# First group of a graph-attention kernel taken by pairs of graphs instead of by input chunks

### What does this kernel compute?

```python
q = (x @ Wq.T).reshape(B, N, NUM_HEADS, HEAD)      # B, N, HIDDEN = 64, 128, 384; HEAD = 32
k = (x @ Wk.T).reshape(B, N, NUM_HEADS, HEAD)
v = (x @ Wv.T + bv).reshape(B, N, NUM_HEADS, HEAD)
a = jnp.einsum('bnhd,bmhd->bhnm', q, k) * SCALE + encoding_bias[:, None, :, :]   # encoding_bias = adj
pad_mask = jnp.all(a == 0, axis=-1)
a = jnp.where(pad_mask[..., None], -jnp.inf, a)
a = jnp.nan_to_num(jax.nn.softmax(a, axis=-1))
o = jnp.einsum('bhnm,bmhd->bnhd', a, v).reshape(B, N, HIDDEN)
out = layernorm(x + o @ Wo.T + bo)
```

### Which lines change?

In the first group the input comes in two halves of two graphs each (all features) in place of three feature chunks, and so does the adjacency. Keys, queries and scores of the first chunk are computed for one pair and then for the other; the second pair's products go to the third projection bank and to the bank of the values' product. ScalarE, not VectorE, rounds the second part of the keys' weight, and its scaling of the second part of the queries' weight moves behind the first exponentials. The first pass of the next keys' product goes ahead of the second pair's scores.

```diff
             load_weight("k", W_PARTS[0], w_first_loaded["k"])
-            for kc in range(NC):
-                if kc == 2:
+            for i in range(2):
+                if i == 1:
                     load_weight("q", W_PARTS[0], w_first_loaded["q"])
-                sp.dma_start(xT_raw[:, kc], xT[0:1, :, kc].rearrange("o p n -> (o p) n")).then_inc(xT_chunk_loaded[kc], 16)
-            load_adj(0)
+                if i == 1:
+                    load_adj_pair(0)
+                sp.dma_start(xT_raw[:, :, PAIRS[i]], xT[0:1, :, :, PAIRS[i]].rearrange("o p c n -> (o p) c n")) \
+                    .then_inc(xT_pair_loaded[i], 16)
+            load_adj_pair(1)
...
             def first_group():
                 scale_queries_weight(0)
-                copy_qk(0, 0)
-                copy_qk(0, 1)
+                first_pair_copy(0)
+                first_pair_copy(1)
+                second_pair_copy(0)
+                high_keys_weight()
+                second_pair_copy(1)
+                exp_unit(0, 0, False)
                 scale_queries_weight(1)
-                exp_unit(0, 0, False)
                 round_weight("v")
...
             def first_group():
-                high_keys_weight(0)
+                high_keys_weight()
+                low_keys_weight(0)
                 first_xT_hi(0)
-                low_keys_weight(0)
                 first_low_xT(0)
+                low_queries_weight(0)
                 first_xT_hi(1)
                 first_low_xT(1)
-                low_queries_weight(0)
-                first_xT_hi(2)
-                first_low_xT(2)
-                high_keys_weight(1)
+
+                dve.wait_ge(first_pair_scores, 1)
+                dve.wait_ge(neg_adj_done, 2)
+                minus_logits(0, 0)
+                minus_logits(0, 1)
                 low_keys_weight(1)
-
                 logits_waits(0, 0)
-                minus_logits(0, 0)
-                low_queries_weight(1)
-                minus_logits(0, 1)
                 minus_logits(0, 2)
                 minus_logits(0, 3)
+                low_queries_weight(1)
...
+            def first_product(i, pair, passes=range(3)):
+
+                w, cols, nodes = "kq"[i], slice(0, P), PAIRS[pair]
+                bank = (ps_proj + [ps_oT])[2 * pair + i]
+                parts = ((w_hi[w], xT_hi), (w_lo[w], xT_hi), (w_hi[w], xT_lo))
+                done = (w_hi_done[w], w_lo_done[w])
+                for n in passes:
+                    if n < 2:
+                        pe.wait_ge(done[n], 1)
+                    pe.wait_ge((xT_hi_done, xT_hi_done, xT_lo_done)[n], 1 + 2 * pair)
+                    for kc in range(NC):
+                        last = pe.matmul(bank[:, nodes], parts[n][0][:, kc, cols], parts[n][1][:, kc, nodes],
+                                         start=(n == 0 and kc == 0), stop=(n == 2 and kc == NC - 1))
+                if 2 in passes:
+                    last.then_inc((first_pair_product, qk_product)[pair], 1)
+
+            def first_scores(pair):
+                for b in (2 * pair, 2 * pair + 1):
+                    nodes = slice(b * N, (b + 1) * N)
+                    for h in range(HC):
+                        head = slice(h * HD, (h + 1) * HD)
+                        last = pe.matmul(ps_scores[h][:, nodes], q_sb[head, 0, nodes], k_sb[head, 0, nodes],
+                                         start=True, stop=True)
+                last.then_inc((first_pair_scores, scores_done)[pair], 1)
...
                 for _ in range(FILL):
                     pe.matmul(ps_scores[0][:, 0:N], zeros[:], zeros[:], start=True, stop=True)
-                first_product(0, 1)
                 first_product(1, 0)
+                first_product(0, 1, passes=(0, 1))
+                pe.wait_ge(first_pair_copied, 2)
+                first_scores(0)
+                first_product(0, 1, passes=(2,))
                 first_product(1, 1)
-                first_product(0, 2)
-                first_product(1, 2)
-
-                scores(0, 0, False)
+
+                pe.wait_ge(w_hi_done["k"], 2)
+                project_qk(0, 2, passes=(0,))
+
+                pe.wait_ge(logits_done, 2)
+                pe.wait_ge(qk_copied, 2)
+                first_scores(1)
                 pe.wait_ge(w_lo_done["k"], 2)
-                project_qk(0, 2)
+                project_qk(0, 2, passes=(1, 2))
                 pe.wait_ge(w_hi_done["q"], 2)
                 project_qk(0, 3)
                 project_qk(0, 4)
```

More of the change, by code:

```diff
@@ L104, in graph_attention @@
         xT_loaded = sem("xT_loaded")
-        xT_chunk_loaded = [sem(f"xT_chunk_loaded{kc}") for kc in range(NC)]
+        PAIRS = (slice(0, GB * N // 2), slice(GB * N // 2, GB * N))
+        xT_pair_loaded = [sem(f"xT_pair_loaded{i}") for i in range(2)]
+        adj_pair_loaded = sem("adj_pair_loaded")
+        first_pair_product = sem("first_pair_product")
+        first_pair_copied = sem("first_pair_copied")
+        first_pair_scores = sem("first_pair_scores")
         x_loaded = sem("x_loaded")
@@ L176, in load_x, with load_adj_pair @@
                 sp.dma_start(x_rows[:], x[bass.ds(g * GB, GB)].rearrange("b n d -> n b d")).then_inc(x_loaded, 16)
+            def load_adj_pair(i):
+                pair = slice(2 * i, 2 * i + 2)
+                sp.dma_start(adj_raw[:, pair], adj[pair].rearrange("b n m -> n b m")) \
+                    .then_inc((adj_pair_loaded, adj_loaded)[i], 16)
             w_dram = {"k": wkT, "q": wqT, "v": wvT, "o": woT}
@@ L239, in negate_adj @@
                 nc.gpsimd.tensor_tensor(neg_adj[:, b], zeros[:], adj_raw[:, b], ALU.subtract).then_inc(neg_adj_done, 1)
+            pool.wait_ge(adj_pair_loaded, 16)
+            negate_adj(0, 0)
+            negate_adj(0, 1)
             pool.wait_ge(adj_loaded, 16)
-            for b in range(GB):
-                negate_adj(0, b)
+            negate_adj(0, 2)
+            negate_adj(0, 3)
             def low_weight(w):
@@ L368, in first_round_xT, with first_pair_copy, second_pair_copy, high_keys_weight @@
                 nc.scalar.copy(xT_hi[:, kc], xT_raw[:, kc]).then_inc(xT_hi_done, 1)
+            def first_pair_copy(i):
+                act.wait_ge(first_pair_product, i + 1)
+                nc.scalar.copy((k_sb, q_sb)[i][:, 0, PAIRS[0]], ps_proj[i][:, PAIRS[0]]).then_inc(first_pair_copied, 1)
+            def second_pair_copy(i):
+                act.wait_ge(qk_product, i + 1)
+                nc.scalar.copy((k_sb, q_sb)[i][:, 0, PAIRS[1]], (ps_proj[2], ps_oT)[i][:, PAIRS[1]]).then_inc(qk_copied, 1)
+            def high_keys_weight():
+                act.wait_ge(w_loaded["k"], 16)
+                nc.scalar.copy(w_hi["k"][:, :, W_PARTS[1]], w_raw["k"][:, :, W_PARTS[1]]).then_inc(w_hi_done["k"], 1)
             def first_group():
                 scale_queries_weight(0)
-                copy_qk(0, 0)
-                copy_qk(0, 1)
+                first_pair_copy(0)
[4 more added lines that the diff above has]
+                exp_unit(0, 0, False)
                 scale_queries_weight(1)
-                exp_unit(0, 0, False)
                 round_weight("v")
@@ L437, in _, with first_xT_hi, high_keys_weight @@
         def _(dve):
[L438 to L444, removed]
+            def first_xT_hi(i):
+                dve.wait_ge(xT_pair_loaded[i], 16)
+                nc.vector.tensor_copy(xT_hi[:, :, PAIRS[i]], xT_raw[:, :, PAIRS[i]]).then_inc(xT_hi_done, 1 + i)
+            def high_keys_weight():
+                dve.wait_ge(w_first_loaded["k"], 16)
+                nc.vector.tensor_copy(w_hi["k"][:, :, W_PARTS[0]], w_raw["k"][:, :, W_PARTS[0]]).then_inc(w_hi_done["k"], 1)
             def low_keys_weight(n):
@@ L611, in end, with first_low_xT @@
                 last_layer_norms(g)
[L613 to L616, removed]
+            def first_low_xT(i):
+                dve.wait_ge(xT_hi_done, 1 + 2 * i)
+                nc.vector.tensor_tensor(xT_lo[:, :, PAIRS[i]], xT_raw[:, :, PAIRS[i]], xT_hi[:, :, PAIRS[i]].bitcast(F32),
+                                        ALU.subtract).then_inc(xT_lo_done, 1 + i)
             def first_group():
-                high_keys_weight(0)
+                high_keys_weight()
+                low_keys_weight(0)
                 first_xT_hi(0)
-                low_keys_weight(0)
                 first_low_xT(0)
+                low_queries_weight(0)
                 first_xT_hi(1)
                 first_low_xT(1)
-                low_queries_weight(0)
-                first_xT_hi(2)
-                first_low_xT(2)
-                high_keys_weight(1)
+                dve.wait_ge(first_pair_scores, 1)
+                dve.wait_ge(neg_adj_done, 2)
+                minus_logits(0, 0)
+                minus_logits(0, 1)
                 low_keys_weight(1)
                 logits_waits(0, 0)
-                minus_logits(0, 0)
-                low_queries_weight(1)
-                minus_logits(0, 1)
                 minus_logits(0, 2)
```

(1 more changed line is left out.)

### What did one profiled run look like?

The page is one execution under the profiler, slowest core; times in us unless marked ns, Lnnn a source line. Parts: engine busy times, 40 slices in busy tenths (PEclk is TensorE's granted clock), DMA queues, the critical chain, the costliest instruction groups (busy, mean ns, idle before and its releaser), DMA issues.

```text
span 616.3 us, 19104 instructions
## 1 busy us (share of the span) xinstructions
PE 605.4 (98%) x5882; PEld 533.6 (87%) x5882; DVE 560.7 (91%) x2578; ACT 474.0 (77%) x1877; POOL 371.6 (60%) x392
## 2 busy tenths in 40 slices
PE   8989999999999999999999999999999999999995
PEld 7867989889898988989889898898989889898895
DVE  5998998999899999999999989998999999999997
ACT  3988786887868877787787868877688777877891
POOL 1675674757657466583756747466574665837752
PEclk9999999999999999999999999999999999999999
DMA  8220031311303131031310313113031310313102
GB/s 280 88 71 2 5 118 54 120 51 47 123 1 119 51 102 69 0 119 51 119 51 3 116 50 119 51 49 122 0 119 51 108 62 0 119 51 103 53 2 103
DMA packets 30695, 44.99 MB, mean 73 GB/s; under 512 B 1232, under 2 KB 28368, under 8 KB 30672
## 3 DMA queue, kind: packets, MB, share of 16 engines
q1 hardware_dynamic: 30672, 44.70, 21.2%
HBM read 32.11 MB, written 12.58 MB: 73 GB/s over the span
## 4 chain that ended last, share of the span: by engine, by line
PE 93%; DVE 4%; ACT 2%; issue 1%; POOLq 0%; POOL 0%; DVEq 0%
PE ps_proj L772 30%; PE ps_proj L792 17%; PE ps_proj L782 16%; PE ps_scores L817 13%; PE ps_scores L808 8%; PE ps_oT L829 8%; DVE neg_logits L467 2%; ACT probs L338 1%; PE ps_scores L883 1%; DVE row_scale L502 1%; DVE abs_max L475 0%; DVE v L517 0%; ACT q_sb L348 0%; PE ps_proj L750 0%; PE ps_proj L752 0%
## 5 line engine op out<-in xcount | busy, mean ns | idle before, releaser
L338 ACT ACTIVATE probs<-neg_logits,neg_max 128x128 f32<-128x128 f32 x768 | 300.2, 403 | 96.1 <-DVE neg_max L467 96.1
L265 POOL TENSOR_TENSOR probs<-probs,row_scale 128x512 f32<-128x512 f32 x192 | 204.0, 1066 | 218.6 <-DVE row_scale L488 210.6
L467 DVE CUSTOM_DVE_ANT_0 neg_logits<-ps_scores,neg_adj 128x128 f32<-128x128 f32 x768 | 166.0, 286 | 1.1 <-PE ps_scores L808 0.8
L338 ACT ACTIVATION_READ_ACCUMULATOR probs<-neg_logits,neg_max 128x1 f32 x768 | 153.4, 200 | 0.0
L475 DVE TENSOR_REDUCE abs_max<-neg_logits 128x4 f32<-128x512 f32 x192 | 126.2, 676 | 0.0
L354 ACT COPY probs_T<-ps_scores 128x512 f32<-128x512 f32 x189 | 96.9, 600 | 16.4 <-PE ps_scores L817 16.4
L817 PE MATMUL ps_scores<-ident,probs 128*128 128x128 f32 x768 | 91.9, 273 | 1.6 <-DVE neg_max L467 1.6
L817 PEld LDWEIGHTS ps_scores<-ident,probs 128*128 128x128 f32 x768 | 86.4, 141 | 5.8 <-DVE neg_max L467 2.7
L792 PE MATMUL ps_proj<-wo_hi,oT_hi 128*128 128x384 f32 x189 | 65.9, 349 | 0.0
L467 DVE DVE_READ_ACCUMULATOR2_ANT neg_max<- 128x1 f32 x768 | 64.1, 84 | 0.0
L792 PE MATMUL ps_proj<-wo_hi,oT_lo 128*128 128x384 f32 x189 | 64.0, 338 | 0.0
(11 more groups left out here) (82 smaller groups left out, 1054.6 us busy)
## 6 DMA issues: line engine op xcount, KB each, us to landing
xT_raw<-in_xT SPq DMA_DIRECT2D x15, 768.0 KB, 5.6
x_rows<-in_x SPq DMA_DIRECT2D x15, 768.0 KB, 4.5
out<-y SPq DMA_DIRECT2D x15, 768.0 KB, 3.6
adj_raw<-in_adj SPq DMA_DIRECT2D x16, 256.0 KB, 3.7
xT_raw<-in_xT SPq DMA_DIRECT2D x3, 256.0 KB, 4.3
x_last<-in_x SPq DMA_DIRECT2D x1, 768.0 KB, 6.1
out<-y_last SPq DMA_DIRECT2D x4, 192.0 KB, 2.0
wv_raw<-in_wvT SPq DMA_DIRECT2D x1, 576.0 KB, 7.8
```

The source lines that it names most:

```text
L265: nc.gpsimd.tensor_tensor(e, e, row_scale[:, u % E_RING].unsqueeze(2).to_broadcast([P, HC, N]), ALU.mult).then_inc(probs_scaled, 1)
L338: last = nc.scalar.activation(probs[:, r, h], neg_logits[:, u % A_RING, h], ACT.Exp, scale=-1.0, bias=neg_max[:, r, h:h + 1], accum_out=ex ...
L467: last = nc.vector.tensor_tensor_reduce(out=neg_logits[:, u % A_RING, h], in0=ps_scores[h][:, b * N:(b + 1) * N], in1=neg_adj[:, b], scale ...
```

### How fast was the old version?

| what | value |
|---|---|
| median of 3 runs | 618.64 us |
| the profiled execution, its own time | 618.2 us |
| its span in the profile | 616.3 us |
| TensorE matmul busy | 605.4 us, 98% |
| VectorE busy | 560.7 us, 91% |
| ScalarE busy | 474.0 us, 77% |
| GpSimd busy | 371.6 us, 60% |
| chain that ended last | TensorE 93%, VectorE 4%, ScalarE 2% |
| granted TensorE clock | 0.998 of full speed |

### What was predicted before the run?

VectorE was taken to bound the first 23 us, through its second-chunk logits start at 23.13 us. Starting at about 22.85 us instead would bring 0.3 us to the end: 618.64 - 0.3 = 618.3 us, range 617.1 to 619.3.

### Faster or slower?

Change in run time: +0.3%.

| | kernel before | changed kernel |
|---|---|---|
| median of 9 executions | 618.33 us (617.78 to 618.82) | 619.57 us (619.17 to 620.94) |
| profiled execution, own time | 618.2 us | 619.17 us |
| its span | 616.3 us | 617.4 us |

The changed kernel is slower: the ratio is 1.003 with a 95% interval of 1.0022 to 1.0038, 1.4 to 2.3 us; the medians are 1.24 us apart. Its nine executions fall in two clusters, five at 619.17 to 619.57 us and four at 620.74 to 620.94 us; those of the kernel before lie in one. The profiled execution is of the lower cluster.

A forecast was written before the change was run, and what follows sets the result against it.

The forecast's parts named there:

- Only the start of the second chunk's logits can reach the end: VectorE's second chunk of logits, starting at 23.13 us: only an earlier or later start there was said to change the kernel's end.
- The first pair's scores are out at about 10.4 us and the first exponential starts near 12.4 us: First chunk: scores for one pair at 10.4 us, where all four graphs ended at 12.69; first exponential 1.3 us earlier than 13.72.
- TensorE gains nothing, and at about 13.3 us has done what it had done before by then: TensorE after the second pair's scores, at about 13.3 us: claimed level with its earlier progress, neither ahead nor behind.
- It then waits some 0.5 us for the later weights: TensorE after about 13.3 us: claimed wait of some 0.5 us for weights now prepared later.
- The second scores end near 22.8 us: Second chunk's scores on TensorE: claimed to end near 22.8 us, not 22.37 us, with VectorE starting at about 22.85 us.
- the slack that the prediction itself had put at 0.76 us: Time between the end of the second chunk's scores (22.37 us) and VectorE's start on its logits (23.13 us).
- The last exponential of the chunk gains 0.45 us: ScalarE's last first-chunk exponential, ending at 22.51 us before: claimed about 0.45 us earlier, most of the 1.3 us given back.
- The way to the other side: half-width products cost more than half: Products by pairs clearly above half cost and growing weight waits: second scores 1.3 us late, about 619.2 us; slower given 0.12.

### Why was the prediction wrong?

The forecast was 618.3 us, a gain of 0.3 us with a range of 617.1 to 619.3 us; measured were 619.57 us against 618.33 us, a loss.

**The main cause: TensorE reaches the second chunk's scores 1.84 us late (23.04 us, not 21.20 us). Its first product starts 1.19 us later, because the first piece of the input is now half of it and not a third, and behind that it waits for two weights that ScalarE and VectorE now prepare later.** Some 0.7 us of this is free, since VectorE would have been ready only later anyway; the other 1.15 us is VectorE's later start (24.28, not 23.13 us) and reaches the end of the kernel whole: from that start to the end, eight profiled executions, of the two kernels and five variants of them, take 593.1 to 593.2 us. That lateness of the scores suffices was shown by putting 1.8 us of idle products before them in the kernel before and changing nothing else: 619.24 us against 618.22 us. What the order of the weights costs was shown, with the clock held up by a longer warm-up in both, by putting both weights early: 619.47 us became 618.32 us, 0.10 us from the kernel before. The scores were then still 0.99 us late in the profiled execution, 0.3 us beyond the free part. The other half, the old input with the new order of the weights, was not run; by the sum (1.84 - 1.19 = 0.65 us) it would have stayed within the free part, which is an estimate.

**The second cause, not foreseen at all: the clock.** 8 of 15 executions of the changed kernel took 1.3 us longer still than the other seven (620.7 us and above). In the one that was profiled TensorE stood idle for 1.57 us between its warm-up and the first product, and its granted clock was then 0.58 and 0.57 from 8 to 12 us, which alone made the first scores 1.54 us later. With four more warm-up products, all eleven executions lay at 619.12 to 619.79 us, and with both weights early as well, eleven more at 618.0 to 618.52 us; both were run on another chip than the repetition with the short warm-up (the kernel before took 618.22 us on each), so it is not shown that the chip has no part in it. Whether the length of the gap decides, or the moment at which the clock had risen in the warm-up, was not separated. The Trainium skill, on the page "TensorE: Matmul & The Clock Gate", section "What's actually happening", says that the array's clock has two levels, 1.2 and 2.4 GHz, that the low one is the default and that activity releases it. The trace agrees: in the long execution the granted clock was 0.50 from 9 to 11 us and 1.00 from 12 us on, and the records of the warm-up start 0.21 us apart at first, as at 0.50, and 0.11 us apart later.

Point by point:

- *Only the start of the second chunk's logits can reach the end.* Right, to 0.1 us in every profile.
- *The first pair's scores are out at about 10.4 us and the first exponential starts near 12.4 us.* Right in direction, short in size: 10.39 + 0.73 = 11.12 us and 13.02 us. The pair's input was rounded from 5.64 us on, not 5.3 us, and its first product came at 6.48 us, 1.2 us after that of the kernel before (5.29 us).
- *TensorE gains nothing, and at about 13.3 us has done what it had done before by then.* This is the step that failed: it put the cost of TensorE's later start at nothing. With the second pair's scores done and one more pass, TensorE was 1.08 us behind (14.40 us), nearly the 1.19 us by which its first product was late. From the first product on it worked almost without a wait until 12.5 us, so the later second piece of the input (rounded from 8.68 us on, not 7.70 us) did not hold it up; the chain of waits goes from the first piece through TensorE to ScalarE's copy of the second pair's keys (11.70 us) and its rounding of the keys' weight behind that copy, which TensorE got only for 12.86 us.
- *It then waits some 0.5 us for the later weights.* Right in kind: for the queries' weight 0.63 us, and 0.76 us with the restart; putting the queries' weight back alone gave 0.67 us, and the keys' weight with it another 0.37 us.
- *The second scores end near 22.8 us.* They ended at 23.04 + 1.17 = 24.21 us. The two terms were each short, and the sum crossed the slack that the prediction itself had put at 0.76 us; beyond it every tenth counts. The forecast of 22.8 us lay only 0.3 us from the edge of that slack, and a loss got a chance of 0.12.
- *The last exponential of the chunk gains 0.45 us.* It ended at 23.17 us, 0.66 us later than the 22.51 us of before: the queries' weight (0.83 us) now stands between the exponentials and takes up the early start, so that the second unit of exponentials starts at 16.83 us (16.81 us before), and ScalarE's copy of the second chunk's queries then waited 0.46 us for the late TensorE. VectorE could so have started at about 23.8 us at the earliest, an estimate from its last work ahead of the logits (it ended at 23.58 us, and 0.22 us stood behind it before): this path, too, was late, but less than the scores.
- *The way to the other side: half-width products cost more than half.* The time it named, 619.2 us, is near the lower cluster's 619.5 us, but that part of its reason was not so. Fifteen products of 256 columns took 1.79 us in the chain, 0.119 us each, half of the 0.233 us of one of 512 (before, fourteen from 7.34 to 10.60 us). The other part, that the waits for weights grow, was so. The Trainium skill, page "TensorE: Matmul & The Clock Gate", section "Back-to-back issue gap", gives 262 and 518 cycles at the high clock for products of the two widths on their own, which is an estimated 0.109 and 0.216 us at 2.4 GHz; the trace agrees on the half, with each product some 0.01 to 0.02 us longer.

Computing by pairs itself neither gained nor lost anything to speak of: with the weights early and the clock held, the kernel took 618.32 us against 618.22 us (ratio 0.9999, 0.999 to 1.0008). Early first exponentials do not help where the next step waits for twelve passes on TensorE that cannot start earlier.

That the 1.08 us comes from the first product's later start is read from the timelines; no run moved the input back alone.

### What carries over to other kernels?

When work at the start is cut into pieces that come out earlier, follow the engine that is busiest afterwards, not the first result: what counts is when it is through with everything ahead of the next hand-over, and each preparation moved behind a copy or an exponential is a wait on it. Where a forecast lies a few tenths from the end of a slack, price the far side too. And a late first product opens a gap behind a warm-up: lengthen the warm-up to reach it, and look at the granted clock of a long execution, not only of a typical one, and at the spacing of equal products beside it.

### What did the runs show of the hardware?

- An idle gap of TensorE at the start of 1.57 us (changed kernel) and 2.18 us (both weights early) was followed by a granted clock of 0.50, in the stretches from 9 to 11 us and from 8 to 10 us. A gap of 0.85 us in a short execution of the changed kernel, and one of 1.26 us with the queries' weight early, were not followed by it. So the same program fell or did not fall, from one execution to the next.
- The granted clock read 1.00 in the first 5 us of the long and the short execution alike, but the records of the ten warm-up products started 0.21 us apart, the spacing of the same records at a granted clock of 0.50; at 1.00 later on it was 0.11 us. The spacing fell to 0.11 us at 4.96 us in the changed kernel's long execution and at 4.11 us in that with both weights early, and not before 5.21 us in the short one.
- The arrival of the same first input varied between executions by 0.66 us: it was rounded from 5.62 us (queries' weight early) to 6.28 us (both weights early) on.
